# Products of the identity in the steps without expert products

### Which function is being tuned?

```python
x = _layernorm(x + _L0_attn_ref(x, ...))              # "A" in the kernel
x = _layernorm(x + _L0_xattn_ref(x, ctx, mask0, ...)) # "B"
x = _layernorm(x + _L0_ffn_ref(x, ...))               # experts ("C")
x = _layernorm(x + _L1_attn_ref(x, ...))              # agent attention ("D")
x = _layernorm(x + _L1_xattn_ref(x, ctx, mask1, ...)) # "E"
x = _layernorm(x + _L1_ffn_ref(x, ...))               # fp8 product ("F")

# the experts
h = gelu(einsum('td,edf->tef', xt, w1)) * einsum('td,edf->tef', xt, v1)
y = einsum('tef,efd->ted', h, w2)
out = sum(top-2 expert_weights * y of these experts) + bias
```

### What does the change do?

In a step that has no expert products, but has a slot at one of the three later stages, each of the four calls of expert_products issues three products of the identity with itself, 512 columns each, into pA or pB. No instruction reads them, and they set and wait for no semaphore.

```diff
+            def keep_clock(i, p, x):
+
+                if not any(slot_at(i, p - lag) for lag in (1, 2, 3)):
+                    return
+                for _ in range(3):
+                    pe.matmul((pA, pB)[x % 2][:].rearrange("p (g c) -> p g c", g=NQ), ident16[:],
+                              ident16[:].unsqueeze(1).to_broadcast([128, NQ, 128]), start=True, stop=True)
+
             def expert_products(i, p, x):
 
                 n, r = expert_step(i, p)
                 if n is None:
+                    keep_clock(i, p, x)
                     return
```

### Where does the old version spend its time?

How to read it: one execution, slowest core, us unless ns; L and a number is a source line. 1 busy time by engine, 2 the same in 40 slices (tenths; PEclk the granted TensorE clock), 3 DMA queues, 4 the chain that set the end, 5 groups by cost and what they waited for, 6 DMA issues and landing times.

```text
span 1753.5 us, 35483 instructions
## 1 busy us (share of the span) xinstructions
PE 1381.6 (79%) x13578; PEld 909.3 (52%) x13578; DVE 1035.3 (59%) x2595; ACT 778.1 (44%) x1431; POOL 619.7 (35%) x1179
## 2 busy tenths in 40 slices
PE   3675778878898788888888888978898888988564
PEld 2443445555565455555565565655565555665432
DVE  3443456465666666666766667666666666656353
ACT  2322444544455444644455444643555445534131
POOL 3413232253234523354334523353233533243321
PEclk9666889998999899998999899998999899999565
DMA  4001000000000000000000000000000000000000
GB/s 124 1 14 33 7 1 13 18 1 1 13 13 7 1 13 7 19 1 1 13 19 7 2 13 7 19 1 1 14 18 7 1 1 7 13 1 19 1 7 7
DMA packets 34295, 20.56 MB, mean 12 GB/s; under 512 B 14416, under 2 KB 34000, under 8 KB 34128
## 3 DMA queue, kind: packets, MB, share of 16 engines
q1 hardware_dynamic: 31712, 17.38, 3.6%
q10 hardware_dynamic: 2416, 0.91, 0.2%
HBM read 16.18 MB, written 2.10 MB: 10 GB/s over the span
## 4 chain that ended last, share of the span: by engine, by line
PE 32%; DVE 15%; issue 15%; POOL 8%; ACT 5%; DVEq 0%; POOLq 0%; ACTq 0%
PE pR L475 6%; DVE sc L1174 4%; PE pY L624 3%; PE pR L521 3%; DVE smax L1184 3%; POOL Pq L991 2%; ACT P L824 2%; PE pO L543 1%; PE pA L650 1%; PE pR L662 1%; PE pO L534 1%; PE pA L651 1%; PE pA L652 1%; PE pM L449 1%; PE pO L593 1%
## 5 line engine op out<-in xcount | busy, mean ns | idle before, releaser
L824 ACT ACTIVATE P<-pR 120x512 f32<-120x512 f32 (+1 forms) x384 | 208.4, 594 | 361.8 <-PE pR L521 361.1
L1012 POOL TENSOR_TENSOR rstd<-ve,half 128x1 f32<-128x1 f32 x96 | 54.8, 570 | 602.1 <-DVE ve L1261 602.1
L1184 DVE TENSOR_REDUCE smax<-sc 128x8 f32<-128x960 f32 (+1 forms) x192 | 224.5, 1169 | 2.1 <-issue 0.6
L624 PE MATMUL pY<-w,ffn_buf 128*128 128x128 f32 (+1 forms) x1536 | 219.3, 287 | 8.2 <-DVE ffn_buf L1337 6.2
L1174 DVE TENSOR_TENSOR sc<-pR,mask 128x480 f32<-128x480 f32 x256 | 155.3, 647 | 98.4 <-PE pR L490 53.6
L624 PEld LDWEIGHTS pY<-w,ffn_buf 128*128 128x128 f32 (+1 forms) x1536 | 193.8, 197 | 18.1 <-issue 9.0
L953 POOL TENSOR_SCALAR split<-qk 128x128 f16<-128x128 f32 (+1 forms) x288 | 89.8, 337 | 231.3 <-ACT vaug L799 135.3
L1174 DVE TENSOR_TENSOR sc<-pR,causal 128x512 f32<-128x512 f32 x128 | 82.1, 683 | 88.2 <-POOL Pq L991 53.3
L475 PE MATMUL pR<-ident_big,mp 128*120 128x512 f16 x256 | 108.0, 422 | 31.2 <-DVE sc L1174 31.1
L809 ACT ACTIVATE splitT<-pM 128x1024 f16<-128x1024 f16 x96 | 98.7, 1029 | 75.9 <-PE pM L462 75.8
L534 PE MATMUL pO<-P,vaug 120*32 120x128 f32 (+1 forms) x3072 | 119.7, 304 | 9.0 <-ACT P L824 8.9
(11 more groups left out here) (257 smaller groups left out, 2984.3 us busy)
## 6 DMA issues: line engine op xcount, KB each, us to landing
x0T<-in_xT SPq DMA_DIRECT2D x8, 256.0 KB, 2.9
x<-in_x SPq DMA_DIRECT2D x8, 256.0 KB, 3.2
out<-yout SPq DMA_DIRECT2D x8, 256.0 KB, 2.3
ctxBT<-in_ctxT SPq DMA_DIRECT2D x8, 240.0 KB, 2.8
ctxET<-in_ctxT SPq DMA_DIRECT2D x8, 240.0 KB, 2.6
mask<-in_mask SPq DMA_DIRECT2D x8, 240.0 KB, 2.7
ffn_buf<-in_w SPq DMA_DIRECT2D x1, 1408.0 KB, 9.1
ffn_buf<-in_v SPq DMA_DIRECT2D x1, 1408.0 KB, 9.1
```

What stands on the lines that cost most here:

```text
L624: last = pe.matmul(pY[:, 128 * b:128 * b + 128], Hh[0:m, c % 4, 128 * b:128 * b + 128], w2[0:m, e, q, :], start=(q == 0 and b == 0), stop= ...
L824: act.activation(P[0:mw(st), j, :, :], bank_of("T", k, j)[0:mw(st), :].rearrange("p (g c) -> p g c", g=NQ), ACT.Exp).then_inc(s_exp, 1)
L1184: dve.tensor_reduce(smax[:, u % 2, js, :], sc[:, js, :, 0:mw(st)], AX.X, ALU.max).then_inc(s_max, 1)
```

### What were the times without the change?

| | |
|---|---|
| median of three runs | 1769.96 us (1767.21 to 1770.49) |
| the profiled execution | 1755.68 us, span 1753.5 us |
| mean granted TensorE clock | 0.900 |
| busy: PE, DVE, ACT, POOL | 1381.6, 1035.3, 778.1, 619.7 us |
| chain that ended last | PE 32%, DVE 15%, issue 15%, POOL 8%, ACT 5% |
| first and last start of an expert product (L650) | 188.4 us, 1613.7 us |

### Faster or slower?

New time over old: 0.9962, so close to no change.

| | before | after |
|---|---|---|
| median of 20 runs each | 1773.3 us (1766.34 to 1777.94) | 1767.56 us (1756.44 to 1773.54) |
| ratio, after to before | | 0.9962 (95% interval 0.9943 to 0.998) |
| span of the profiled execution | 1753.5 us | 1758.4 us |
| mean granted clock in it | 0.900 | 0.924 |

The account below looks back on a forecast made before the run. TensorE at a low clock was taken to set much of the pace at the head and end. A head gain of 12 us less an end loss of 2 us gave about 10 us gained: 1760 us, from 1744 to 1776 us.

Parts of the forecast that it names:

- The clock would rise: Head and end: TensorE's granted clock rises from about 0.63 and 0.67 to 0.85, returning about 24 and 8 us.
- About half of the products would hide in waits: Added products hide in TensorE's waits: some 18 of 30 us at the head, about 8 of 18 at the end.
- The end would lose 2 us: Last six steps: 72 products cost about 18 us, about 8 us hide, clock returns about 8 us: loss 2 us.
- The head would gain 12 us: Head: 120 products cost about 30 us, some 18 us hide, higher clock saves about 24 us: net 12 us gained.
- The last three products of a step would be mere cost: In each step, the last three of twelve products stand before the transposed scores, with no wait, and count.
- The strongest way to the other side: Waits still drop the clock, half of the products' 91 us shows, kernel takes about 1795 us; chance of slower 0.20.

### Why was the prediction right in sum and wrong in its parts?

The prediction gave 1760 us, about 10 us faster, in a range of 1744 to 1776 us. The measured median is 1767.56 us against 1773.3 us, 6.7 us faster by the ratio. The direction and the mechanism hold, the size was taken half too large, and the parts were put in the wrong places: the head was to gain 12 us and gained nothing that can be seen, the end was to lose 2 us and made the gain. That the sum came this near is luck in part, as the two errors have opposite signs.

**The main cause of the gain.** Unread products of the identity stand in waits of TensorE in the last eight steps, lift its granted clock there from 0.62 to 0.80, and the kernel's own products get shorter: the 32 products with the exponentials took 1.08 us where they took 1.93 us, and a whole step 10.7 us where it took 13.9 us. The stretch from the last expert product to the end took 135.6 and 136.8 us in two traces with the twelve products and 139.3 to 143.0 us in four traces without (two of them of kernels that compute only two of the eight groups). With the products of the last eight steps alone the kernel ran at a ratio of 0.9971 (0.9948 to 0.9994), and with those of the head alone at 1.0008 (0.9983 to 1.0033).

**The clock would rise.** Right in direction, and nearly in size. The prediction took 0.63 and 0.67 to rise to 0.85 at both ends. In the changed kernel the head had 0.84 between 88 and 132 us and 0.79 as a whole, the end 0.96 in the last steps and 0.80 as a whole.

**About half of the products would hide in waits.** The prediction had 18 us of them hide at the head and 8 us at the end. At the end it holds: TensorE's time without work fell by 10 us (62.4 to 52.0 us). In a last step, three products took 0.75 us out of a wait of 1.16 us for the exponentials, and three more took all of a wait of 0.72 us. At the head it fails: there the time without work fell by 4 us only (53.8 to 49.9 us). When the number of products was doubled, 216 more of them added about 22 us of the 47 us for which they occupy TensorE.

**The end would lose 2 us.** This step failed. It charged 18 us of products against 8 us hidden and 8 us of clock. Measured, the end gained 2.5 us in the traces before and after, and about 4 us in the mean of all traces. The term that was too small is what the clock gives back: by an estimate from the trace (from each three added products to the start of the next instruction) the products took some 25 us there, 10 us of it hidden, so the kernel's own products must have become some 17 us shorter. The clock rose further than assumed, to 0.96 instead of 0.85 in the last steps. The sum also left out 24 of the 216 products, those of the two steps right behind the last expert product; they did no harm, as these two steps took 20.0 us instead of 20.8 us. The loss feared is there only where work on E, the last attention, starts again at a low clock: from the first transposition of E to its first output product the time grew from 30.0 to 33.3 us. The next two output products then came after 11.5 and 10.7 us instead of 12.7 and 13.9 us.

**The head would gain 12 us.** This step failed too. The clock rose nearly as forecast, and by the same estimate the products from 44 us on took some 28 us and the kernel's own became some 22 us shorter, which is close to the forecast of 30 and 24 us. The term that failed is what hides in waits, 4 us instead of 18 us. The three steps of A between 61 and 122 us took 59.2 us instead of 61.3 us, but no gain of the whole head was seen: the first expert product started at a mean of 190.1 us in three traces with the products and 190.8 us in three without. Two costs took the gain back. Together they made 34.0 us, from the fourth output product of A to the output product behind the wait for GpSimd, into 40.0 us:

- Behind a wait of 10 to 13 us, for GpSimd's splitting of the weights, TensorE starts at the low clock. Three added products there cost 1.5 us in each of two places, with hardly a wait to hide in, and that step grew from 7.0 to 10.0 us.
- The added products ahead of the scores hold up VectorE, by the order of its program, which has the scores (sc) before the normalisation of A's result (xa). In the last step of A, TensorE began on xa 8.3 us after the output product instead of 6.5 us, and in the step before it 7.8 us instead of 6.2 us. The load of the weights that GpSimd splits stands in its queue behind a transfer that waits for the last xa, and was issued 9.1 us after that output product instead of 7.2 us. The load itself took 10.2 us instead of 9.1 us; why stays open.

That step on VectorE and in the queue (SPq), before; TensorE's output product started at 121.99 us:

```profile
126.05 1.22 DVE L1174 TENSOR_TENSOR sc<-pR,mask 128x480 f32<-128x480 f32 x2 [1.10 <-PE pR L490]
...
127.87 0.34 DVE L1273 TENSOR_SCALAR xa<-res,mv,rstd 128x128 f32<-128x128 f32 x1
...
129.20 0.51 SPq L392 DMA_DIRECT2D ffn_buf<-in_v  x1
```

After; the output product started at 121.07 us:

```profile
127.23 1.22 DVE L1183 TENSOR_TENSOR sc<-pR,mask 128x480 f32<-128x480 f32 x2 [3.20 <-PE pR L490]
...
128.86 0.34 DVE L1282 TENSOR_SCALAR xa<-res,mv,rstd 128x128 f32<-128x128 f32 x1
...
130.19 0.51 SPq L392 DMA_DIRECT2D ffn_buf<-in_v  x1
```

In the first two of these steps of A the products did hide: xa came 9.2 us after the output product before and after, as VectorE there waits for GpSimd (Pq, 3.56 us before and after in the second of them) and not for TensorE's scores. The prediction had read all of these waits as room. It was room only where the normalisation waited for something else than the scores.

**The last three products of a step would be mere cost.** Wrong, and misplaced. The prediction put them ahead of the transposed scores, with no wait behind them. The third three stand there; the last three stand ahead of the second half of the scores, and TensorE's waits for pcs and kvm, results of VectorE, follow (0.5 and 2.0 us before the change). With only the first nine products the kernel ran at a ratio of 1.001 (0.9984 to 1.0036), so the last three are needed. In the one trace without them the head's clock between 60 and 122 us was 0.67, and with them 0.83. One step of the changed kernel shows both threes (L634):

```profile
91.56 0.30 PE L432 MATMUL pM<-ident,xa 128*128 128x128 f32 x1 [3.30 <-DVE xa L1282]
91.79 0.73 PE L556 MATMUL pO<-Pq,carry_w 128*32 128x64 f32 x32
92.45 1.46 PE L634 MATMUL pA<-ident 128*128 128x512 f16 x3
93.71 1.06 PE L471 MATMUL pR<-ident_bf,causal_bf 128*128 128x512 bf16 x2
...
96.29 0.81 PE L634 MATMUL pB<-ident 128*128 128x512 f16 x3
97.04 0.39 PE L490 MATMUL pR<-splitT 24*128 24x120 f16 x8
...
100.06 0.43 PE L581 MATMUL pO<-kvm,qT 128*64 128x128 f32 x2 [2.00 <-DVE kvm L1234]
100.42 0.60 PE L471 MATMUL pR<-ident_bf,causal_bf 128*128 128x512 bf16 x2
```

The same place behind the wait for kvm without the last three products:

```profile
101.42 0.69 PE L581 MATMUL pO<-kvm,qT 128*64 128x128 f32 x2 [2.02 <-DVE kvm L1234]
102.04 1.04 PE L471 MATMUL pR<-ident_bf,causal_bf 128*128 128x512 bf16 x2
```

The third three take 1.46 us at 92.45 us, 0.9 us after the end of a wait of 3.30 us and at a granted clock of 0.50; the last three take 0.81 us at 96.29 us, at 1.00. This is the oscillation that the Trainium skill describes (TensorE: Matmul & The Clock Gate, section "HAM oscillation — how this bites in real kernels"): waits between bursts of products let the clock fall, and each burst pays again for raising it. The trace agrees, with those two durations inside one step. With the last three in place, the products behind the wait for kvm took 0.43 and 0.60 us; without them they took 0.69 and 1.04 us in this step, as before the change (0.69 and 1.03 us).

**The strongest way to the other side**, that the waits would hold the clock down and the time go to 1795 us, did not come. Even with twice as many products the kernel took 1782.66 us.

What stays open: whether the head gains 1 to 2 us. With its products alone the interval reaches from 3 us faster to 6 us slower. Open too is how the 6.7 us divide, as the end's stretch shows 2.5 to 4 us in the traces and the end's products alone gave 5 us (1 to 9 us) in the runs.

### What carries over to other kernels?

Work that nobody reads can pay on TensorE where the granted clock is low and the place already ends in a wait: look at the trace for such waits, place by place, and at what the other engines' programs have behind the work that you delay. The same products were plain cost behind a long wait, where the clock had fallen and hardly a wait followed, and here about half of what was added beyond the first twelve products of a step showed in the time. Where a gain of 5 us stands against executions that spread over 17 us, one pair of traces can point the wrong way; cut them into stretches and compare only those that the change touches.

### What did the runs show of the hardware?

- The time of one kernel goes with its granted clock from run to run. In 29 runs of the kernel before, the mean clock lay between 0.886 and 0.902 and the time between 1757.1 and 1778.55 us, with a correlation of -0.76: by a straight line, 10 us less for each 0.01 of clock. The Trainium skill says (TensorE: Matmul & The Clock Gate, section "What's actually happening") that the number of products at the low clock varies from run to run of one kernel. These runs agree as far as the mean clock shows it, and the time varied by 1.2% with it.
- A higher mean clock is not in itself a shorter time. With the products of the head alone the mean clock was 0.906 against 0.894 in the 29 runs, and the time was the same (ratio 1.0008). Twenty-four products in a step brought it to 0.928, and the kernel became slower (ratio 1.0086). By the line, an estimate, these would have gained 12 and 34 us; what the added products cost took it back.
- With the products the head was also steadier, as far as three traces each can show it: 189.8 to 190.4 us with them, 188.4 to 194.7 us without.
